# The last attention head is finished by query blocks, inside the score steps and the experts

### What does this kernel compute?

```python
q, k, v = heads(layernorm(x) @ W.T + b)            # 16 heads x 8, S = 2048
scores = (q @ k.T) / sqrt(8) * decay_mask          # mask = sum_n mix[h,n] * dp[h,n] ** |i-j|
x = x + (softmax(scores) @ v) @ Wo.T + bo
z = layernorm(x)
p = softmax(z @ Wr + br)                           # 8 experts
gate = p * (cumulative sum of sorted p < 0.8, first always kept)
x = x + sum_e gate[:, e] * (relu(z @ W1[e] + b1[e]) @ W2[e] + b2[e])
```

### What does the change do?

The last head's sums are made, copied and sent block by block: block 0 at step 246, block 1 at 250, block 2 at 254, block 3 after the second expert unit. Block 0 goes through reciprocal, spread (step 250), output product (251), root (252), transposes (254) and router (256) within the step loop. Blocks 1 to 3 do so within the experts, during the 32 units of the block ahead of them, at fixed units (`chain_at`). The reciprocal is cut in halves of 256 columns, one bank (`quarter[3]`) takes all these products, and the units of block 0 begin as soon as block 0 is through. Work moves between engines: GpSimd splits `w2` and adds up the gated experts, both on VectorE before, and adds the output bias to the residual after its last step. VectorE casts `w1` ahead of block 0's scaling and subtracts after its norm. Some tiles lie elsewhere, so that the blocks' tiles do not overlap.

```diff
-    return k if (t - 18) % T == 0 and 0 <= k < H else None
+    return k if (t - 18) % T == 0 and 0 <= k < H - 1 else None
...
+def last_sum_at(t):
+    i = (t - (STEPS - T) - 6) // BT
+    return i if t % BT == 2 and 0 <= i < NB - 1 else None
...
-FIRST_STEP, LAST_STEP = -LEAD, STEPS + 4
+FIRST_STEP, LAST_STEP = -LEAD, STEPS + 2
...
+SCALE_AT, WO_AT, ROOT_AT, TURN_AT, ROUTER_AT = STEPS - 6, STEPS - 5, STEPS - 4, STEPS - 2, STEPS
...
@@ sync @@
+            def last_rows(i):
+                sp.wait_ge(b_used, ring_of_last_sum(i) + 1)
+                if i >= 1:
+                    sp.wait_ge(rz_ready, HALVES * i)
+                sp.dma_start(oT[D * (H - 1):D * H, QB * i:QB * (i + 1)], usum[32 * i:32 * i + D, :]).then_inc(u_out, 16)
+                sp.dma_start(zc[D * (H - 1) + i:D * (H - 1) + i + 1, :],
+                             usum[32 * i + D:32 * i + D + 1, :]).then_inc(u_out, 16)
...
+                if last_sum_at(t - 1) is not None:
+                    last_rows(last_sum_at(t - 1))
...
+                if i == 1:
+                    last_rows(NB - 1)
...
@@ gpsimd @@
-                if t == STEPS - 12:
-                    pool.wait_ge(x1_in, 16)
-                    pool.tensor_tensor(x1, x1, bvo[:, 1:2, :].broadcast_to([P, T, E]), ALU.add).then_inc(x1_biased, 1)
+            pool.wait_ge(x1_in, 16)
+            pool.tensor_tensor(x1, x1, bvo[:, 1:2, :].broadcast_to([P, T, E]), ALU.add).then_inc(x1_biased, 1)
+            pool.wait_ge(w2_in, 16)
+            pool.wait_ge(b_made, SCORES[STEPS - T - 1] + BT)
+            pool.tensor_copy(w2h[:], w2).then_inc(w2_high, 1)
+            pool.wait_ge(w2_high, 1)
+            pool.tensor_tensor(w2l[:], w2, w2h[:].bitcast(F32), ALU.subtract).then_inc(w2_split, 1)
+            for n in range(NB * X):
+                i, e = divmod(n, X)
+                if e >= 1:
+                    pool.wait_ge(y_scaled, n + 1)
+                    pool.wait_ge(y_added, added(n - 1))
+                    pool.tensor_tensor(yacc[:, i % 2, :], yacc[:, i % 2, :], ytmp[:, n % 2, :], ALU.add)\
+                        .then_inc(y_added, 1)
@@ scalar @@
+            def last_sums_out(i):
+                rows = slice(32 * i, 32 * i + D + 1)
+                e = ring_of_last_sum(i)
+                act.wait_ge(b_made, e + 1)
+                act.wait_ge(u_out, 16 * 2 * NB * (H - 1))
+                act.activation(usum[rows, :], B[e % BRING][rows, :], ACT.Copy).then_inc(b_used, 1)
+            def turned_out(i):
+                act.wait_ge(transposed2, i + 1)
+                act.activation(x2T[:, QB * i:QB * (i + 1)], quarter[3], ACT.Copy)
+                act.activation(xH[i], quarter[3], ACT.Copy).then_inc(x2_copied, 1)
+            def second_root(i):
+                act.wait_ge(bn2_done, 2 * BT * (i + 1))
+                rows = slice(BT * i, BT * (i + 1))
+                act.activation(rstd[:, rows], mv[:, rows, 1], ACT.Sqrt, bias=cols[:, 4:5]).then_inc(sqrt2_done, 1)
+            def route_exp(i):
+                rows = slice(BT * i, BT * (i + 1))
+                act.wait_ge(rt_step, RT_STEPS * i + 3)
+                act.activation(lg[:, rows, :], lg[:, rows, :], ACT.Exp).then_inc(rt_exp, 1)
...
+                        if t == ROOT_AT:
+                            second_root(0)
+                        if t == TURN_AT:
+                            turned_out(0)
+                        if t == STEPS + 1:
+                            route_exp(0)
...
+                    if i >= 1 and g == chain_at(i) + ROOT:
+                        second_root(i)
+                    if i >= 1 and g == chain_at(i) + TURN:
+                        turned_out(i)
+                    if i >= 1 and g == chain_at(i) + ROUTE_EXP:
+                        route_exp(i)
+                if g == 1:
+                    last_sums_out(NB - 1)
...
@@ tensor @@
+            def last_sum(i):
+                e = ring_of_last_sum(i)
+                pe.wait_ge(pv_out, NB * (H - 1) + i + 1)
+                pe.wait_ge(b_used, e - BRING + 1)
+                pe.matmul(B[e % BRING][32 * i:32 * i + D + 1, :], groups[:], pvs[:, i, :],
+                          start=True, stop=True, skip_group_check=True).then_inc(b_made, 1)
+            def spread(i):
+                pe.wait_ge(rz_ready, HALVES * (i + 1))
+                if i == 0:
+                    pe.wait_ge(sel_ready, NB)
+                    pe.wait_ge(a_free, 3 * STEPS)
+                else:
+                    pe.wait_ge(rt_step, RT_STEPS * (i - 1) + 1)
+                pe.matmul(quarter[3], sel[:, i, :], zr[i % 2], start=True, stop=True, skip_group_check=True)\
+                    .then_inc(rb_made, 1)
+            def output(i):
+                pe.wait_ge(oT_scaled, i + 1)
+                for t in range(BT):
+                    c = BT * i + t
+                    mm = pe.matmul(quarter[3][:, P * t:P * (t + 1)], oT[:, P * c:P * (c + 1)], wo[:],
+                                   start=True, stop=True, skip_group_check=True)
+                mm.then_inc(wo_made, 1)
+            def turn(i):
+                pe.wait_ge(normed2, BT * (i + 1))
+                for t in range(BT):
+                    mm = pe.transpose(quarter[3][:, P * t:P * (t + 1)], xn2[:, t, :], ident[:])
+                mm.then_inc(transposed2, 1)
+            def router(i):
+                pe.wait_ge(x2_copied, i + 1)
+                for t in range(BT):
+                    c = QB * i + P * t
+                    mm = pe.matmul(quarter[3][:, X * t:X * (t + 1)], x2T[:, c:c + P], wrv[:],
+                                   start=True, stop=True, skip_group_check=True)
+                mm.then_inc(rt_made, 1)
...
+                if t == SCALE_AT:
+                    spread(0)
+                if t == WO_AT:
+                    output(0)
+                if t == TURN_AT:
+                    turn(0)
+                if t == ROUTER_AT:
+                    router(0)
...
-            pe.wait_ge(sel_ready, NB)
-            pe.wait_ge(rz_ready, 1)
-            for i in range(NB):
-                pe.matmul(quarter[i], sel[:, i, :], zc[:], start=True, stop=True, skip_group_check=True)\
...
             def down_product(g):
+                if g == 0:
+                    pe.wait_ge(w2_split, 1)
+                    pe.wait_ge(b_used, RING[LAST_STEP] + 1)
...
-            pe.wait_ge(w_split, 2)
+            pe.wait_ge(w1_split, 1)
             for g in range(UNITS + DOWN_LAG):
                 if g < UNITS:
                     up_product(g)
+                if g == 1:
+                    last_sum(NB - 1)
+                for i in range(1, NB):
+                    if g == chain_at(i) + SPREAD:
+                        spread(i)
+                    if g == chain_at(i) + OUTPUT:
+                        output(i)
+                    if g == chain_at(i) + TURN:
+                        turn(i)
+                    if g == chain_at(i) + ROUTER:
+                        router(i)
...
@@ vector @@
+            def inverse(i, h):
+                dve.wait_ge(u_out, 16 * 2 * (NB * (H - 1) + i + 1))
+                c = slice(QB // HALVES * h, QB // HALVES * (h + 1))
+                dve.reciprocal(zr[i % 2][:, c], zc[:, c]).then_inc(rz_ready, 1)
+            def scaled(i):
                 dve.wait_ge(rb_made, i + 1)
                 cols_ = slice(QB * i, QB * (i + 1))
+                dve.tensor_tensor(oT[:, cols_], oT[:, cols_], quarter[3], ALU.mult).then_inc(oT_scaled, 1)
+            def residual(i):
+                dve.wait_ge(x1_biased, 1)
                 dve.wait_ge(wo_made, i + 1)
                 rows = x1[:, BT * i:BT * (i + 1), :]
+                dve.tensor_tensor(rows, rows, quarter[3].rearrange("p (t e) -> p t e", e=E), ALU.add)\
                     .then_inc(x1_ready, 1)
                 dve.wait_ge(x1_ready, i + 1)
                 statistics(x1, i, bn2_done)
+            def second_norm(i):
+                if i >= 1:
+                    dve.wait_ge(transposed2, i)
+                normalise(xn2, x1, i, sqrt2_done, rstd2_ready, normed2)
+            def low_rows(i):
                 dve.wait_ge(x2_copied, i + 1)
+                dve.tensor_tensor(xL[i], x2T[:, QB * i:QB * (i + 1)], xH[i].bitcast(F32), ALU.subtract)\
                     .then_inc(xL_ready, 1)
...
-            def add_gated(n):
...
+            for h in range(HALVES):
+                inverse(0, h)
+            dve.wait_ge(w1_in, 16)
+            dve.wait_ge(b_made, SCORES[STEPS - T - 1] + BT)
+            dve.tensor_copy(w1h[:], w1).then_inc(w1_high, 1)
+            scaled(0)
+            residual(0)
+            second_norm(0)
+            dve.wait_ge(w1_high, 1)
+            dve.tensor_tensor(w1l[:], w1, w1h[:].bitcast(F32), ALU.subtract).then_inc(w1_split, 1)
+            low_rows(0)
+            route_scores(0)
+            for n in range(RT_STEPS - 3):
+                route_link(0, n)
             for g in range(UNITS + DOWN_LAG + 2):
-                for i in range(NB):
```

(121 more changed lines are left out.)

### What did one profiled run look like?

The page is one execution under the profiler, slowest core; times in us unless marked ns, Lnnn a source line. Parts: engine busy times, 40 slices in busy tenths (PEclk is TensorE's granted clock), DMA queues, the critical chain, the costliest instruction groups (busy, mean ns, idle before and its releaser), DMA issues.

```text
span 1077.0 us, 19054 instructions
## 1 busy us (share of the span) xinstructions
PE 979.7 (91%) x6680; PEld 546.5 (51%) x6680; DVE 831.6 (77%) x1514; ACT 832.0 (77%) x1593; POOL 360.8 (33%) x478
## 2 busy tenths in 40 slices
PE   1279999999999999999999999999988479999998
PEld 1144454444544444454444544544432368888886
DVE  6387888888888888888888888898880647776865
ACT  2437889889888888889889888888854058988985
POOL 7543444345444445444445344441150000000000
PEclk9657999999999999999999999999975669999999
DMA  3582535255362534635355362564300003314310
GB/s 88 101 150 45 116 70 111 59 105 100 67 120 58 116 70 84 118 70 109 62 102 100 68 118 58 116 159 78 117 2 2 2 2 78 79 21 69 63 37 10
DMA packets 32712, 83.48 MB, mean 78 GB/s; under 512 B 10945, under 2 KB 17737, under 8 KB 26217
## 3 DMA queue, kind: packets, MB, share of 16 engines
q1 hardware_dynamic: 31488, 81.30, 37.6%
q10 hardware_dynamic: 1128, 0.97, 0.3%
HBM read 15.98 MB, written 1.11 MB: 16 GB/s over the span
## 4 chain that ended last, share of the span: by engine, by line
PE 69%; ACT 18%; DVE 5%; issue 3%; SPq 2%; DMA 2%; ACTq 0%; POOLq 0%; POOL 0%; DVEq 0%
PE PV L721 19%; PE B L688 16%; ACT probs L567 13%; PE A L655 9%; PE A L808 3%; PE A L809 3%; PE A L810 3%; PE B L808 3%; PE B L809 3%; PE B L699 3%; PE B L810 3%; ACT parts L512 2%; PE B L627 1%; PE B L745 1%; PE PV L793 1%
## 5 line engine op out<-in xcount | busy, mean ns | idle before, releaser
L567 ACT ACTIVATE probs<-B 128x512 f32<-128x512 f32 x1024 | 533.4, 599 | 84.8 <-PE B L688 84.2
L940 DVE TENSOR_REDUCE mx<-A 128x1 f32<-128x1024 f32 x256 | 313.4, 1224 | 116.7 <-PE A L655 115.0
L688 PE MATMUL B<-stageQ,stageK 50*128 50x512 f32 (+2 forms) x1280 | 376.0, 403 | 0.9 <-DMA stageQ<-nmT 0.3
L655 PE MATMUL A<-stageK,stageQ 48*128 48x512 f32 (+2 forms) x1536 | 316.9, 384 | 25.1 <-DMA stageQ<-parts 20.4
L688 PEld LDWEIGHTS B<-stageQ,stageK 50*128 50x128 f32 x1280 | 193.5, 196 | 179.3 <-ACT probs L567 107.0
L721 PE MATMUL PV<-probs,vh 128*32 128x512 f32 x2048 | 282.1, 624 | 0.0
L947 DVE TENSOR_REDUCE mx<-A 128x1 f32<-128x896 f32 x256 | 276.5, 1080 | 0.0
L655 PEld LDWEIGHTS A<-stageK,stageQ 48*128 48x128 f32 x1536 | 193.5, 194 | 48.7 <-issue 22.7
L699 PE MATMUL B<-ident,dm 64*128 64x64 f32 x512 | 123.3, 241 | 15.1 <-ACT nmT L552 9.7
L430 POOL CAST nmp<-nm 128x4 fp32r<-128x4 f32 x64 | 13.9, 217 | 347.2 <-DVE nm L959 347.2
L699 PEld LDWEIGHTS B<-ident,dm 64*128 64x128 f32 x512 | 71.4, 139 | 63.9 <-ACT nmT L552 36.7
(11 more groups left out here) (141 smaller groups left out, 1024.1 us busy)
## 6 DMA issues: line engine op xcount, KB each, us to landing
stageK<-parts SPq DMA_DIRECT2D x64, 320.0 KB, 5.5
stageQ<-parts SPq DMA_DIRECT2D x64, 256.0 KB, 3.4
stageK<-parts SPq DMA_DIRECT2D x64, 160.0 KB, 5.7
stageQ<-parts SPq DMA_DIRECT2D x64, 128.0 KB, 3.6
stageQ<-parts SPq DMA_DIRECT2D x64, 64.0 KB, 3.2
stageQ<-nmT SPq DMA_DIRECT2D x256, 4.0 KB
parts<-in_w SPq DMA_DIRECT2D x2, 2048.0 KB, 9.2
gates_a<-scratch SPq DMA_DIRECT2D x2, 1536.0 KB, 14.4
```

What stands on the lines that cost most here:

```text
L567: act.activation(probs[:, (BT * t + c) % PROBS, :], B[e % BRING][:, :], ACT.Exp)\
L655: return pe.matmul(out_, query_rows(k, i, v, DOT, P * r, P), key_rows(k, j, v, DOT, c0, cn), start=True, stop=True, skip_group_check=True)
L688: return pe.matmul(out_, key_rows(k, j, v, SHIFTED, P * r, P), query_rows(k, i, v, SHIFTED, c0, cn), start=True, stop=True, skip_group_che ...
L940: dve.tensor_reduce(mx[:, n % 2, r, 0:1], A[0][:, :], AX.X, ALU.max).then_inc(a_free, 1)
```

### How fast was the old version?

| | |
|---|---|
| median of three runs | 1079.29 us (1076.48 to 1080.8) |
| the profiled execution: its own time, its span in the trace | 1078.84 us, 1077.0 us |
| busy: PE, DVE, ACT, POOL | 979.7 (91%), 831.6 (77%), 832.0 (77%), 360.8 us (33%) |
| granted TensorE clock, mean of the span | 0.937 of full speed |

### Did it help?

New time over old: 0.971, so faster.

The changed kernel takes 1049.14 us (median of four runs, 1045.16 to 1053.76) against 1080.05 us for the kernel before beside it: a ratio of 0.971 (95% interval 0.964 to 0.977). The profiled execution took 1050.38 us, with a span of 1048.6 us and a mean granted clock of 0.963.

The account below looks back on a forecast made before the run. Three bounds in turn: TensorE's wait to 798 us and half-clock last steps, 42 us of phases, then TensorE in the experts. Experts from 815 or 830 plus 222 us end at 1037 or 1052; 1045 between, plus 2; likeliest 1046, range 1031 to 1063.

Parts of the forecast that it names:

- two cases: Start of the experts at about 815 us at full clock, or near 830 at half; held about equally likely.
- 29 us of slow steps: Last score steps: if the clock stays at half, the seven remaining steps take 29 us and experts begin near 830.
- ScalarE's 4: During the last score steps: ScalarE also gets a root with two table loads of 1.28 us and two copies, 4 us.
- The last maxima should reach TensorE at about 793.: Before the last score steps: VectorE no longer starts on the weights at once, so TensorE gets the maxima about 793 us.
- Seven steps at the full clock, 17 us: Last score steps: four exps of 0.6 us on ScalarE set a step, about 2.45 us, 17 in all.
- 7 us of waits in the experts: Experts: 7 us added for waits, late gates and GpSimd's split of w2.
- 205 us become about 222.: First expert product to the end: three blocks' work 9 us, waits 7, GpSimd's slower last sum 1, on 205.
- 9 were forecast for three blocks: Experts: spread, output, transposes and router about 3 us a block at full speed, 9 us for blocks 1 to 3.
- Slower, if the in-order chains stopped TensorE in each block and the clock stayed at half behind each.: Experts: 30 us for the clock, 18 for waits, 9 of work, start at 830, about 1093 us; chance of slower 0.03.

### Why the prediction held, and which of its terms did not

The forecast was 1046 us in a range of 1031 to 1063, and 1049.14 us was measured. The direction, the size and the total of the experts came out; the way through the last steps did not. That the number came so close is in part luck. 1046 lay in the middle between two cases, a start of the experts at 815 us with the clock at full and one near 830 at half; they started at 826.7 us, mostly at the full clock, for a reason in neither case. The 830 is not the sum of its own terms either: 793 and 29 us of slow steps make 822, or 826 with ScalarE's 4.

**The main cause.** The gain of 30.9 us has two parts, and block 0's place inside the last steps is neither. With nothing but one wait added to the kernel before, which keeps VectorE off the weights until GpSimd has split the last maxima, the kernel took 1062.3 us instead of 1079.1: 16.9 us. The rest comes from working by blocks: with block 0's chain put wholly behind the last step, the block sums still made and sent during the steps, and blocks 1 to 3 in the experts, it took 1050.1 us, 12.2 us less again. The traces of these two kernels show what that consists of. From the last product with the values to the first spread, where the sums are copied, sent and inverted, 12.7 us passed with the one wait alone (815.6 to 828.3 us) and none with the sums sent by blocks (the product ended and the spread began at 814.4 us). From the first spread to the first expert product it was 29.3 us for four blocks and 11.0 us for one; but the experts with the other three blocks in them took 222.2 us instead of 204.0. By these two traces the 18.3 us that blocks 1 to 3 save ahead of the experts are paid back within them, and what stays is the way of the sums. No run has one without the other, so this division is read and not tested. VectorE's time for the weights does not explain the gain: with the one wait alone it was through with both at 808.6 us, 49 us ahead of the first expert product. Block 0's place inside the steps adds nothing that can be measured (1049.1 us with it, 1050.1 us with its chain behind the steps). The two parts do not simply add: with VectorE's split of w1 put first again in the changed kernel, the time rose by 5.9 us, not 16.9.

**"The last maxima should reach TensorE at about 793."** Held: GpSimd was through with them at 794.2 us, and TensorE did not wait for them. What keeps VectorE off the weights at that moment is block 0's two reciprocals, 3.35 us from 793.6 us on. GpSimd's two small operations took 0.19 and 0.20 us instead of 2.19 and 4.39. The Trainium skill, page "SBUF — State Buffer", section "Who interferes with whom", says that GpSimd and VectorE share one pair of ports, that a VectorE cast in a two-port mode holds it against GpSimd for the whole instruction, as an operation with two inputs in SBUF does against a GpSimd operation that reads SBUF, and that the loser waits until the end. The traces agree: in the kernel before, these two small operations ended within 0.1 us of VectorE's cast of 2.29 us and subtraction of 4.42 us.

**Seven steps at the full clock, 17 us, with 4 us for ScalarE, so that the experts begin at about 815; or near 830 at half clock.** This is the step that failed. The clock was at full until 814 us, and yet the experts began at 826.7: 33.0 us behind the last maxima, where 17 and 4 were forecast. Three terms were missing or too small. The steps by themselves were taken too short: with the one wait added to the kernel before, and nothing of block 0 in the steps, 21.9 us passed from GpSimd's split of the last maxima to the last product with the values, since a step took 2.67 us and not 2.45 and the first of them began 2.8 us after the split. Nothing was counted for TensorE's own new products, which stand between the steps: two block sums, spread, output, transposes and router took 6.5 us in the changed kernel (0.84 and 1.69, 1.05, 1.09, 0.62, 1.19). With the root's table loads out and GpSimd's split of w2 held back, the clock was at full through all steps, these products took 5.4 us, and the way took 27.5 us: the 21.9 and the products, with nothing else to be seen. The other 5.5 us of the 33.0 go with ScalarE's root, for which, with the copies, 4 were forecast: its two table loads halted TensorE for most of 810 to 814 us, and half clock followed until 817.5 us. So half clock was a consequence of the halt and not the alternative that the forecast made of it; with the loads out and the split held back there was neither. A second half-clock stretch from 824.4 us on, with no such halt ahead of it, stays unexplained. Taking out the loads alone did not bring these 5.5 us back.

**GpSimd's split of w2, which the forecast counted only among 7 us of waits in the experts.** It runs in two operations, 5.67 and 8.87 us here, in the same stretch as block 0's chain, and operations of VectorE in that chain stand behind it. VectorE's cast of w1 took 4.99 us instead of 2.29 behind the bias of 4.55 us, and block 0's norm 3.78 instead of 1.12. Without the root's table loads the norm took 5.34 us and the time stayed at 1049.2 us. With the split of w2 held back behind the norm, the subtraction that makes block 0's low part took 6.91 us instead of 0.69 (1050.4 us). With both changes, TensorE ran through the steps at the full clock and the experts' first product came 27.5 us after the last maxima instead of 33.0; but a routing operation of 0.19 us took 7.29, and the time was 1048.0 us (ratio to before 0.965 to 0.972, against 0.964 to 0.977 for the change). So the saving exists and is caught by the next VectorE operation. Just ahead of it, with the same subtraction running, two operations with one input in SBUF took their usual 0.19 us. The same section of the Trainium skill says that such operations, outside the two-port modes, do not contend, and the trace agrees. Whether a split of w2 in small pieces, or placed elsewhere, lets the saving through was not tried.

**"205 us become about 222."** Held, 221.9 us, with its parts off. The stretch from the first to the last expert product, before:

```profile
872.08:1064.68 192.60, 188.94 (x821) 153.60 (x822) 135.00 (x253) 164.04 (x263) 0.00 (x0) 0.97 0.24 49
1064.68:1077.00 12.32, 7.11 (x28) 4.59 (x27) 4.66 (x7) 1.27 (x2) 0.00 (x0) 0.79 0.07 21
```

and after:

```profile
826.73:1033.84 207.11, 201.32 (x893) 159.50 (x890) 151.76 (x278) 172.56 (x279) 45.04 (x26) 0.98 0.21 46
1033.84:1048.60 14.76, 8.82 (x28) 5.65 (x27) 3.71 (x5) 1.27 (x2) 3.03 (x3) 0.69 0.06 18
```

TensorE's busy time grew by 12.4 us, where 9 were forecast for three blocks (a block's spread, output, transposes and router took 3.7 us there and not 3, and the sum of block 3, 1.0 us, was not counted); its idle time in the stretch grew by only 2.1 us (3.7 to 5.8), where 7 were set aside for waits, late gates and the split of w2; and the end grew by 2.4 us, where 1 was, with GpSimd's last sums on the chain and a lower clock. The waits are mostly those of the spread on the halved reciprocal (1.67 us each in the chain). With the block 0 chain behind the steps the same part was 222.2 us, and with only the one wait added to the kernel before it stayed at 204.0: the 17 us are the price of doing three blocks inside the experts, and the experts' start 32 us earlier (825.3 against 857.5) pays for it. The total came out because two terms that were too small and one that was too large cancelled.

**Slower, if the in-order chains stopped TensorE in each block and the clock stayed at half behind each.** Did not happen: the granted clock in the experts was 0.98 against 0.97 before.

### What carries over to other kernels?

Before overlapping phases, look for a small operation that takes ten times its usual duration and ends together with a big one on another engine; here one wait in the right place was worth more than half of the whole rebuild. When work is pulled into a stage, count what it puts into the queue of the engine that bounds that stage, not only into the idle ones. And when removing a wait changes nothing, look in the trace for which operation took it over before dropping the idea: here it moved from ScalarE's tables to the norm, to the low part, to the routing.

### What did the runs show of the hardware?

In these runs, which VectorE operations stood behind GpSimd followed from their kind and not from their size. An operation of 32 columns with both inputs in SBUF took 7.29 us beside a subtraction of 4096 columns on GpSimd, while a reduction of 32 columns just ahead of it took 0.19 us with that subtraction already running. One large input alone did not spare an operation: the cast of w1 (4.99 us instead of 2.29) and the scaling of block 0's norm (3.78 instead of 1.12) read one large tensor and stood behind GpSimd as well. GpSimd's own cast of 4096 columns took 3.59 us with VectorE idle or on an operation that reads PSUM (in the changed kernel with w1 split first), and 7.67 us when it began with VectorE's 4.42-us subtraction running.

After the same idle time of 4.8 us the clock behaved in two ways. In the kernel before it stayed at half until about 829.5 us, though TensorE was busy with score products for 4.9 of every 5 us up to 825; with w1 split first in the changed kernel it rose again at about 809.5 us, while TensorE ran a spread right behind a block sum. What sets this apart is not settled by these runs.
